# Self-attention maxima from tiles of 64 queries of two heads, and squares written in summing order, in a one-core decoder layer

## The chip, the cores and the metric

The kernel runs on one core of one Trainium2 chip. The metric is the device time of one execution in microseconds (us). Before the change the median of three runs is 736.92 us, from 735.76 to 737.23.

The engines are named as the profile names them: PE (TensorE: matrix products and transposes, with PEld for its weight loads), DVE (VectorE), ACT (ScalarE), POOL (GpSimd) and SP (SyncE, which issues the DMAs). Each engine works through its own list of instructions in order; semaphores tie the lists together.

## What is computed

One decoder layer on 16 samples of 256 tokens and 256 features: causal self-attention with 16 heads of 16 features that share one key and one value head, cross-attention with 16 heads and RMS-normalised queries and keys, and a feed-forward product with clipping. Each is added to its input and normalised. From the reference:

```python
q = qkv[..., :D].reshape(Bv, Tv, H, HEAD_D).transpose(0, 2, 1, 3)
k = qkv[..., D:D + HEAD_D]
v = qkv[..., D + HEAD_D:]
att = jnp.einsum('bhqd,bkd->bhqk', q, k) * scale
att = jnp.where(causal[None, None, :, :], att, -jnp.inf)
att = jax.nn.softmax(att, axis=-1)
...
x = _layernorm(x + _L0_attn_ref(x, L0_attn_w_attn, L0_attn_w_proj), axis=-1)
x = _layernorm(x + _L0_xattn_ref(x, ctx_1024, L0_xattn_Wq, L0_xattn_Wkv, L0_xattn_Wproj, L0_xattn_q_gamma, L0_xattn_k_gamma), axis=-1)
x = _layernorm(x + _L0_ffn_ref(x, L0_ffn_weights, L0_ffn_scale, L0_ffn_bias), axis=-1)
```

## The kernel before

**Samples and order.** The 16 samples go through a software pipeline. `ORDER` holds, for each engine, one turn of steps; `maxS:3@1` in turn i stands for part 3 of step maxS for sample i - 1. `program_of` unrolls 16 turns and more, and leaves out what has no sample, so that the first and last turns (the fill and the tail) are thinner. The order of work on an engine is that list and nothing else. Steps with S belong to self-attention, with X to cross-attention.

**One self-attention.** qS and kvS (lines 372 and 384) project the sample. Queries and keys are split into bfloat16 parts by ACT and DVE (qS, qMid, qRest, qLow and kHigh, kRest, kMid, kLow), and six DMAs on SP (qSstack, line 321) stack the query parts into `qaS`, 96 rows, so that a bfloat16 product gives a score of float32 quality. maxS (PE, `maxS_`, line 406) makes the scores for the row maxima alone, with queries on the partitions, in 12 tiles: eight of two heads with queries 128 to 255 against all 256 keys, four of four heads with queries 0 to 127 against keys 0 to 127. A last product with an identity (lines 419 and 425) adds -1e30 above the diagonal: 256 columns in a wide tile, 512 in a narrow one. DVE reduces each tile to maxima (lines 829 and 832) in `peakS`. mS (line 450) transposes the maxima; ACT and DVE write the negated maxima in two parts; SP copies them as rows 96 and 97 of `qaS` (line 334). qkS (lines 463 and 467) then makes 12 chunks of scores with keys on the partitions and the maximum already subtracted, ACT takes their exponential into `ptS0` and `ptS1` (line 702), POOL zeroes what lies above the diagonal (`mask`, line 1062, 6 a sample), and pvS (lines 499 and 503) multiplies with the values in two halves. otS, t1S, t2S, t3S evict, transpose, divide and project.

**One cross-attention** has the same steps (kv, kX, qX, stacks, 16 maxX tiles reduced at line 843, mX, 16 chunks qkX with expX, pvX in halves, t1X, t2X, t3X), without a mask. Its queries and keys are normalised first: ACT squares them (kSq and qSq, line 731) into `squares`, DVE sums 16 squares for each head (kSum and qSum, line 974), POOL takes the power -0.5 (rsK and rsQ, line 1075), DVE multiplies (kN and qN, line 985). Features lie as (half, feature of the head, head), so that the 16 features of a head are 8 elements apart.

**Banks.** PE writes into four work banks of PSUM in turn (`bank_turns`), three score banks, and one output bank for pvS and pvX. A step waits until the consumer of its bank's last use has drained it: DVE for maxS, maxX, t1, t3 and the rests, ACT for most others. So DVE can hold PE up four banks later.

**SP** issues in its own order: the three parts of kX and qX, mS's rows, store, ctx load (loadC), qS's parts, mX's rows, load of the next x (loadX), load of the residual (loadR).

## Time and profile before

| | |
|---|---|
| median of 3 runs | 736.92 us |
| profiled execution, device time | 737.28 us |
| its span, first to last instruction | 735.6 us |
| PE busy | 669.4 us (91%) |
| DVE busy | 578.1 us (79%) |
| ACT busy | 422.6 us (57%) |
| POOL busy | 331.5 us (45%) |
| granted PE clock, mean | 0.965 |
| maxS reductions on DVE (lines 829 and 832) | 128 x 677 ns and 64 x 681 ns |
| sums of squares on DVE (line 974) | 16 x 1086 ns and 16 x 1070 ns |

The shares are averages over a fill of some 100 us, a steady stretch in which the same 40 us repeat, and a tail of some 110 us with thinner turns. PE records overlap one another, so the cost of a step on PE is read from the start of one to the start of the next. A bracket at the end of a timeline row is idle time of that engine ahead of it, and who ended it.

### The profile page before, as it was taken

To read this page: it belongs to the slowest core of one execution; us is meant where nothing else is said; L and a number is where in the kernel's file an instruction comes from. 1 tells how busy PE (TensorE), PEld (TensorE's weight loads), DVE (VectorE), ACT (ScalarE), POOL (GpSimd) and SP (SyncE) were. 2 spreads that over 40 slices of the span, in tenths; PEclk is the share of its full clock that TensorE was granted. 3 is DMA by queue.
4 is the path that set the end of the run, shared out by engine and by line. 5 is a ranking of instruction groups with operands and counts; after the bars stand their busy time and mean duration, and the time that the engine had idled before them with its cause. 6 is when DMAs were issued, how large, how long until landed. Compare 5 with 4: busy or idle time off the path is not lost. (4 is left out here: it accounts for less than half of the span.)

```text
span 735.6 us, 15853 instructions
## 1 busy us (share of the span) xinstructions
PE 669.4 (91%) x5475; PEld 460.7 (63%) x5504; DVE 578.1 (79%) x1176; ACT 422.6 (57%) x849; POOL 331.5 (45%) x305
## 2 busy tenths in 40 slices
PE   5888899999999999999999999999999899968683
...
PEclk9899999999999999999999999999999999998677
...
DMA packets 64512, 58.33 MB, mean 79 GB/s; under 512 B 9136, under 2 KB 64176, under 8 KB 64432
## 3 DMA queue, kind: packets, MB, share of 16 engines
...
q14 instruction: 35, 0.29, 0.1%
...
## 5 line engine op out<-in xcount | busy, mean ns | idle before, releaser
L843 DVE TENSOR_REDUCE peakX<-work 128x2 f32<-128x512 f32 x256 | 158.5, 682 | 10.5 <-PE work L438 10.5
L710 ACT ACTIVATE ptX<-score 128x512 f32<-128x512 f32 x256 | 134.8, 613 | 23.1 <-PE score L479 23.1
L1062 POOL TENSOR_SCALAR_AFFINE_SELECT ptS<-ptS 128x512 f32<-128x512 f32 (+1 forms) x96 | 81.4, 864 | 114.5 <-ACT ptS L702 114.5
L702 ACT ACTIVATE ptS<-score 128x512 f32<-128x512 f32 x192 | 103.2, 605 | 6.0 <-PE score L463 5.9
L438 PE MATMUL work<-kaX,qaX 96*128 96x256 bf16 x512 | 89.1, 278 | 9.0 <-DVE peakX L843 7.1
L479 PE MATMUL score<-qaX,kaX 98*128 98x256 bf16 x512 | 85.3, 287 | 11.6 <-DMA qaX<-negX 10.5
L1075 POOL TENSOR_TENSOR q_rsq<-q_msq,halfpow 128x32 f32<-128x32 f32 x16 | 87.0, 5440 | 2.3
L829 DVE TENSOR_REDUCE peakS<-work 128x2 f32<-128x512 f32 x128 | 80.5, 677 | 9.7 <-PE work L419 9.6
L1075 POOL TENSOR_TENSOR k_rsq<-k_msq,halfpow 128x32 f32<-128x32 f32 x16 | 86.9, 5431 | 2.3
L1083 POOL COPY vaX<-kvraw 128x256 f32<-128x256 f32 x32 | 12.2, 408 | 150.2 <-PE out_bank L518 150.1
L438 PEld LDWEIGHTS work<-kaX,qaX 96*128 96x128 bf16 x512 | 43.9, 98 | 51.7 <-DVE peakX L843 21.6
L479 PEld LDWEIGHTS score<-qaX,kaX 98*128 98x128 bf16 x512 | 48.1, 100 | 29.6 <-DMA qaX<-negX 12.3
L518 PE MATMUL out_bank<-ptX,vaX 128*32 128x256 f32 x1024 | 63.2, 388 | 1.0 <-ACT otX L720 1.0
L1091 POOL TENSOR_SCALAR ve<-mv 128x2 f32<-128x2 f32 x48 | 15.4, 321 | 103.7 <-DVE mv L939 102.2
L369 PE MATMUL work<-wkvx,ctxT 128*128 128x512 f32 x128 | 61.7, 604 | 0.0
L417 PE MATMUL work<-kaS,qaS 96*128 96x256 bf16 x256 | 48.3, 273 | 6.5 <-DMA qaS<-partS 3.2
L625 ACT ACTIVATE kvraw<-work 128x512 f32<-128x512 f32 x32 | 19.1, 598 | 47.2 <-PE work L369 47.2
L518 PEld LDWEIGHTS out_bank<-ptX,vaX 128*32 128x32 f32 x1024 | 30.6, 111 | 24.6 <-ACT ptX L710 3.6
L463 PE MATMUL score<-qaS,kaS 98*128 98x512 bf16 x128 | 42.3, 386 | 3.1 <-ACT ptS L702 1.7
L832 DVE TENSOR_REDUCE peakS<-work 128x4 f32<-128x512 f32 x64 | 40.9, 681 | 0.1
L380 PE MATMUL work<-xT,waq 128*128 128x256 f32 x128 | 33.2, 406 | 6.2 <-DMA waq<-in_w_q 6.2
L945 DVE TENSOR_SCALAR x<-sum,mv,rstd 128x256 f32<-128x256 f32 x96 | 35.0, 407 | 4.6 <-POOL rstd L1096 4.6
...
## 6 DMA issues: line engine op xcount, KB each, us to landing
...
```

What stands on the lines that cost most here:

```text
L369: mm = pe.matmul(w[:, col:col + n], srcT[:, c, t * P:(t + 1) * P], weights[:, c, :], start=(c == 0), stop=(c == DC - 1))
L417: pe.matmul(w[:, j * T:(j + 1) * T], qaS[0:QK_ROWS, 2 * u + j, P:T], kaS[0:QK_ROWS, :], start=(j == 0), stop=False, skip_group_check=True)
L438: mm = pe.matmul(w[:, j * T:(j + 1) * T], qaX[0:QK_ROWS, h + j, t * P:(t + 1) * P], kaX[0:QK_ROWS, h + j, :], start=True, stop=True)
L463: pe.matmul(s[:, :], kaS[:, 0:P], qaS[:, h:h + 2, :], start=True, stop=True)\
L479: mm = pe.matmul(s[:, j * T:(j + 1) * T], kaX[:, h + j, kt * P:(kt + 1) * P], qaX[:, h + j, :], start=True, stop=True)
L518: mm = pe.matmul(out_bank[32 * j:32 * (j + 1), (g % 2) * T:(g % 2 + 1) * T], vaX[:, kt, h, :], ptX[:, kt, h, :], start=(kt == 0), stop=(kt ...
L702: act.activation(dst.rearrange("p h q -> p (h q)"), score_of(b, "S", c)[:, :], ACT.Exp, scale=SCALE)\
L710: act.activation(ptX[:, kt, h:h + 2, :].rearrange("p h q -> p (h q)"), score_of(b, "X", c)[:, :], ACT.Exp, scale=SCALE).then_inc(signal["e ...
L829: dve.tensor_reduce(top[:, 1, 2 * u:2 * u + 2], w[:, :].rearrange("p (h k) -> p h k", h=2), AX.X, ALU.max).then_inc(w.drained, 1)
L843: dve.tensor_reduce(top[:, t, h:h + 2], w[:, :].rearrange("p (h k) -> p h k", h=2), AX.X, ALU.max).then_inc(w.drained, 1)
L1062: pool.affine_select(out=pt, in_=pt, compare_op=ALU.is_ge, fill=0.0, base=0, pattern=[[0, heads], [1, P]], channel_multiplier=-1).then_inc ...
L1075: pool.tensor_tensor(rs[n][:, :], ms[n][:, :], halfpow[:, :], ALU.pow).then_inc(signal[n + "_rs"], 1)
```

## The change

**Tiles of the maxima.** The 256 queries are cut into four blocks of 64. A tile's 128 partitions hold 64 queries of two heads (`qaS` gets the layout head pair, block, head, query), and block i sees keys 0 to 64(i + 1) - 1 only. `MAX_TILES` lists 11 tiles: four of 2 x 256 columns, four of 2 x 192, two of 4 x 128, one of 8 x 64. The causal product now covers only the last 64 keys of each group (128, 128, 256 and 512 columns a tile), with `select`, an identity of 64 for each of two heads, as its weights. DVE reduces `n * keys` elements a tile. qS writes its projection in the new layout; qkS, expS, pvS and the masks address `ptS0` and `ptS1` by it; the mask's pattern has four dimensions.

**Squares.** ACT writes the square of each feature to (half, head, feature), so that DVE's sum reads neighbours; the write has a step of 16 elements.

**Orders.** Each engine's turn is written anew, cut at another place. Of what stands around the changed steps: PE has three maxS tiles ahead of qkX:0, t2S three score chunks earlier, pvX:0 ahead of qkX:12, qS ahead of mS and pvX:1, t1X:1 right behind t1X:0; ACT has otX:0 ahead of kXMid and expX:13, and qMid between q and qSq; DVE has stats2 ahead of kLow and aggr2 behind t1S:0; POOL has rsQ ahead of rstd2; SP has loadR, loadC, store and loadX behind mX.

```diff
--- before.py
+++ after.py
@@ -32,38 +32,45 @@
 NOUT = 1
 SELF_CHUNKS, CROSS_CHUNKS = 12, 16
-MAX_S, MAX_X = 12, 16
+QB = P // DC
+BLOCKS = T // QB
+MAX_TILES = tuple((i, x) for i in reversed(range(BLOCKS)) for x in range(0, HC, 512 // (QB * (i + 1))))
+MAX_S, MAX_X = len(MAX_TILES), 16
 ORDER = {
     "SP": """
-loadR@4 kXstack:0@5 kXstack:1@5 qXstack:0@5 kXstack:2@5 qXstack:1@5 qXstack:2@5 mS@3 store@8 weights:1@3 loadC@3
-qSstack:0@2 qSstack:1@2 qSstack:2@2 weights:0@2 mX@5 loadX
+kXstack:0@5 kXstack:1@5 qXstack:0@5 kXstack:2@5 qXstack:1@5 weights:1@3 qXstack:2@5 mS@3 qSstack:0@2 qSstack:1@2
+qSstack:2@2 weights:0@2 mX@5 loadR@3 loadC@3 store@7 loadX
 """,
     "PE": """
-qkX:11@5 qkX:12@5 maxS:8@2 x2T@6 qkX:13@5 maxS:9@2 qkX:14@5 qkX:15@5 pvX:0@5 qX@4 maxS:10@2 ffn@6 maxS:11@2 t3S@3 mS@2
-pvX:1@5 kv:0@3 qS t1X:0@5 kv:1@3 maxX:0@4 maxX:1@4 qkS:0@2 qkS:1@2 t1X:1@5 maxX:2@4 qkS:2@2 qkS:3@2 maxX:3@4 qkS:4@2
-t2X@5 maxX:4@4 maxX:5@4 qkS:5@2 qkS:6@2 maxX:6@4 t3X@5 qkS:7@2 qkS:8@2 maxX:7@4 qkS:9@2 maxX:8@4 maxX:9@4 maxX:10@4
-qkS:10@2 qkS:11@2 maxX:11@4 pvS:0@2 maxX:12@4 x1T@3 maxX:13@4 maxX:14@4 maxX:15@4 q@3 mX@4 kvS vT@1 kX@3 pvS:1@2
-maxS:0@1 maxS:1@1 qkX:0@4 qkX:1@4 qkX:2@4 maxS:2@1 t1S:0@2 maxS:3@1 qkX:3@4 qkX:4@4 qkX:5@4 maxS:4@1 t1S:1@2 qkX:6@4
-maxS:5@1 qkX:7@4 maxS:6@1 qkX:8@4 qkX:9@4 maxS:7@1 qkX:10@4 t2S@2
+maxS:0@2 maxS:1@2 maxS:2@2 qkX:0@5 qkX:1@5 qkX:2@5 maxS:3@2 t1S:0@3 qkX:3@5 maxS:4@2 qkX:4@5 t1S:1@3 qkX:5@5 qkX:6@5
+maxS:5@2 qkX:7@5 t2S@3 qkX:8@5 maxS:6@2 maxS:7@2 qkX:9@5 maxS:8@2 qkX:10@5 qkX:11@5 pvX:0@5 qkX:12@5 x2T@6 maxS:9@2
+qkX:13@5 qkX:14@5 qkX:15@5 maxS:10@2 qX@4 t3S@3 ffn@6 qS mS@2 pvX:1@5 kv:0@3 t1X:0@5 t1X:1@5 kv:1@3 maxX:0@4 qkS:0@2
+maxX:1@4 qkS:1@2 qkS:2@2 maxX:2@4 t2X@5 maxX:3@4 maxX:4@4 qkS:3@2 qkS:4@2 maxX:5@4 maxX:6@4 qkS:5@2 maxX:7@4 qkS:6@2
+t3X@5 qkS:7@2 qkS:8@2 maxX:8@4 maxX:9@4 maxX:10@4 qkS:9@2 qkS:10@2 maxX:11@4 qkS:11@2 maxX:12@4 pvS:0@2 x1T@3
+maxX:13@4 maxX:14@4 maxX:15@4 q@3 mX@4 kvS kX@3 vT@1 pvS:1@2
 """,
     "ACT": """
-expX:5@5 expX:6@5 expX:7@5 expX:8@5 expX:9@5 expX:10@5 expX:11@5 expX:12@5 expX:13@5 kXMid@4 x2T@6 t2S@3 expX:14@5
-kHigh@1 expX:15@5 qX@4 qXMid@4 otX:0@5 mS@2 otX:1@5 kv:0@3 qS kv:1@3 expS:0@2 expS:1@2 expS:2@2 expS:3@2 t2X@5
-expS:4@2 expS:5@2 kSq@3 expS:6@2 expS:7@2 expS:8@2 expS:9@2 x1T@3 expS:10@2 expS:11@2 kMid@1 qMid mX@4 q@3 otS:0@2
-qSq@3 kX@3 kvT vS@1 otS:1@2 expX:0@4 expX:1@4 expX:2@4 expX:3@4 expX:4@4
+kX@4 kvT@1 otS:1@3 vS@2 expX:0@5 expX:1@5 expX:2@5 expX:3@5 expX:4@5 expX:5@5 expX:6@5 expX:7@5 expX:8@5 expX:9@5
+expX:10@5 kHigh@1 expX:11@5 t2S@3 expX:12@5 x2T@6 otX:0@5 kXMid@4 qX@4 expX:13@5 expX:14@5 expX:15@5 qXMid@4 mS@2
+otX:1@5 qS kv:0@3 kv:1@3 expS:0@2 expS:1@2 expS:2@2 t2X@5 expS:3@2 expS:4@2 expS:5@2 kSq@3 expS:6@2 expS:7@2 expS:8@2
+x1T@3 expS:9@2 kMid@1 expS:10@2 expS:11@2 otS:0@2 mX@4 q@3 qMid qSq@3
 """,
     "DVE": """
-fClip@6 stats1@3 mS@2 setFfn@4 aggr1@3 fSum@6 stats3@6 kRest@1 qRest t1X:0@5 maxX:0@4 maxX:1@4 t1X:1@5 maxX:2@4
-maxX:3@4 maxX:4@4 maxX:5@4 maxX:6@4 kSum@3 setGamma@2 sum2@5 maxX:7@4 ln1@3 maxX:8@4 maxX:9@4 maxX:10@4 maxX:11@4
-maxX:12@4 maxX:13@4 maxX:14@4 maxX:15@4 kN@3 mX@4 kLow@1 stats2@5 aggr2@5 qSum@3 kXRest@3 aggr3@6 maxS:0@1 maxS:1@1
-maxS:2@1 t1S:0@2 ln2@5 maxS:3@1 maxS:4@1 t1S:1@2 maxS:5@1 maxS:6@1 maxS:7@1 qN@3 maxS:8@1 maxS:9@1 kXLow@3 ln3@6
-qXRest@3 fBias@5 maxS:10@1 maxS:11@1 qLow sum1@2 qXLow@3
+ln3@7 qN@4 maxS:7@2 maxS:8@2 maxS:9@2 kXLow@4 maxS:10@2 setGamma@3 qXRest@4 sum1@3 fBias@6 qXLow@4 fClip@6 qLow@1
+fSum@6 mS@2 stats1@3 qRest kRest@1 t1X:0@5 aggr1@3 setFfn@2 t1X:1@5 stats3@6 aggr3@6 maxX:0@4 maxX:1@4 maxX:2@4
+maxX:3@4 maxX:4@4 maxX:5@4 maxX:6@4 kSum@3 maxX:7@4 sum2@5 maxX:8@4 ln1@3 maxX:9@4 maxX:10@4 maxX:11@4 maxX:12@4
+maxX:13@4 maxX:14@4 maxX:15@4 kN@3 mX@4 stats2@5 kLow@1 qSum@3 kXRest@3 maxS:0@1 maxS:1@1 maxS:2@1 maxS:3@1 t1S:0@2
+aggr2@5 maxS:4@1 t1S:1@2 maxS:5@1 maxS:6@1 ln2@5
 """,
     "POOL": """
-vX:0@2 vX:1@2 rstd1@1 mask:0 mask:1 mask:2 rsK@1 mask:3 mask:4 mask:5 rstd2@3 rstd3@4 rsQ@1
+rstd1@1 mask:0 mask:1 mask:2 rsK@1 mask:3 mask:4 mask:5 rsQ@1 rstd2@3 vX:0@1 vX:1@1 rstd3@3
 """,
 }
...
@@ -135,8 +142,8 @@
             return es.enter_context(nc.semaphore(name))
         ident = sb("ident", [P, P])
-        identb = sb("identb", [P, P], BF16)
-        causal = sb("causal", [P, 4, P], BF16)
+        select = sb("select", [P, DC, QB], BF16)
+        causal = sb("causal", [P, QB], BF16)
         halfpow = sb("halfpow", [P, TT * H])
         waq = sb("waq", [P, DC, D])
         wakv = sb("wakv", [P, DC, P])
...
@@ -189,15 +196,16 @@
         restX = {n: sb(n + "_rest", [P, DC, T]) for n in "kq"}
         partX = {n: [sb(f"{n}_parts{j}", [P, PARTS, DC, T], BF16) for j in range(2)] for n in "kq"}
-        qaS = sb("qaS", [ROWS, H, T], BF16)
+        qaS = sb("qaS", [ROWS, HC, BLOCKS, DC * QB], BF16)
         kaS = sb("kaS", [ROWS, T], BF16)
         qaX = sb("qaX", [ROWS, H, T], BF16)
         kaX = sb("kaX", [ROWS, H, T], BF16)
         peak = {n: sb("peak" + n, [P, P]) for n in "SX"}
         neg = {n: sb("neg" + n, [TT * H, 2, P], BF16) for n in "SX"}
-        ptS0 = sb("ptS0", [P, H, T])
-        ptS1 = sb("ptS1", [P, H, P])
+        ptS0 = sb("ptS0", [P, HC, BLOCKS, DC, QB])
+        ptS1 = sb("ptS1", [P, HC, BLOCKS // 2, DC, QB])
         ptX = sb("ptX", [P, TT, H, T])
         vaS = sb("vaS", [P, TT, 2 * HD])
         vaX = sb("vaX", [P, TT, H, 2 * HD])
...
@@ -375,9 +382,12 @@
                 w = Use("qS", 0, b)
                 if w.n:
                     pe.wait_ge(w.drained, w.n)
+                blocks = w[:, :].rearrange("p (i m q) -> p i m q", m=DC, q=QB)
                 for m in range(DC):
                     for c in range(DC):
-                        mm = pe.matmul(w[:, m * T:(m + 1) * T], waq[:, c, m * P:(m + 1) * P], xT[b % 2][:, c, :],
+                        mm = pe.matmul(blocks[:, :, m, :], waq[:, c, m * P:(m + 1) * P],
+                                       xT[b % 2][:, c, :].rearrange("p (i q) -> p i q", q=QB),
                                        start=(c == 0), stop=(c == DC - 1))
                 mm.then_inc(w.filled, 1)
...
@@ -406,25 +416,23 @@
             def maxS_(b, u):
                 if u == 0:
                     if b == 0:
-                        pe.wait_ge(const_set, 7)
+                        pe.wait_ge(const_set, 6)
                     pe.wait_ge(signal["qS_stacked"], done(b, "qS_stacked"))
                     pe.wait_ge(signal["kS_low"], done(b, "kS_low"))
                 w = Use("maxS", u, b)
                 if w.n:
                     pe.wait_ge(w.drained, w.n)
-                if u < 8:
-                    for j in range(2):
-                        pe.matmul(w[:, j * T:(j + 1) * T], qaS[0:QK_ROWS, 2 * u + j, P:T], kaS[0:QK_ROWS, :],
-                                  start=(j == 0), stop=False, skip_group_check=True)
-                    mm = pe.matmul(w[:, :].rearrange("p (h k) -> p h k", h=2)[:, :, P:T], identb[:, :],
-                                   causal[:, 0:2, :], start=False, stop=True, skip_group_check=True)
-                else:
-                    for j in range(4):
-                        pe.matmul(w[:, j * P:(j + 1) * P], qaS[0:QK_ROWS, 4 * (u - 8) + j, 0:P], kaS[0:QK_ROWS, 0:P],
-                                  start=(j == 0), stop=False, skip_group_check=True)
-                    mm = pe.matmul(w[:, :], identb[:, :], causal[:, :, :].rearrange("p h k -> p (h k)"),
-                                   start=False, stop=True, skip_group_check=True)
-                mm.then_inc(w.filled, 1)
+                i, x = MAX_TILES[u]
+                keys = QB * (i + 1)
+                n = 512 // keys
+                for j in range(n):
+                    pe.matmul(w[:, j * keys:(j + 1) * keys], qaS[0:QK_ROWS, x + j, i, :], kaS[0:QK_ROWS, 0:keys],
+                              start=(j == 0), stop=False, skip_group_check=True)
+                pe.matmul(w[:, 0:n * keys].rearrange("p (j k) -> p j k", j=n)[:, :, keys - QB:keys],
+                          select[:, :, :].rearrange("p h q -> p (h q)"),
+                          causal[:, :].unsqueeze(1).to_broadcast([P, n, QB]), start=False, stop=True,
+                          skip_group_check=True).then_inc(w.filled, 1)
             def maxX_(b, u):
                 if u == 0:
...
@@ -496,13 +505,14 @@
                 out_bank = out_of(b, "S", half)
                 for n in range(2):
                     for j in range(4):
-                        pe.matmul(out_bank[32 * j:32 * (j + 1), n * T:(n + 1) * T], vaS[:, 0, :],
-                                  ptS0[:, 8 * half + 4 * n + j, :], start=(n == 0), stop=False, skip_group_check=True)
+                        x, y = 4 * half + 2 * n + j // DC, j % DC
+                        pe.matmul(out_bank[32 * j:32 * (j + 1), n * T:(n + 1) * T], vaS[:, 0, :], ptS0[:, x, :, y, :],
+                                  start=(n == 0), stop=False, skip_group_check=True)
                 for gg in range(2):
                     for j in range(4):
+                        x, y = 4 * half + 2 * gg + j // DC, j % DC
                         mm = pe.matmul(out_bank[32 * j:32 * (j + 1), gg * T + P:(gg + 1) * T], vaS[:, 1, :],
-                                       ptS1[:, 8 * half + 4 * gg + j, :], start=False, stop=True,
-                                       skip_group_check=True)
+                                       ptS1[:, x, :, y, :], start=False, stop=True, skip_group_check=True)
                 mm.then_inc(signal["pvS"], 1)
             def pvX(b, half):
...
@@ -728,7 +737,10 @@
                         act.wait_ge(source.drained, source.n + 1)
                     if b >= 1:
                         act.wait_ge(signal[n + "_ss"], done(b - 1, n + "_ss"))
-                    act.activation(squares[n][:, :, :], src, ACT.Square).then_inc(signal[n + "_sq"], 1)
+                    act.activation(squares[n][:, :, :].rearrange("p t (c h d) -> p (t c) d h", c=DC, d=HD),
+                                   src.rearrange("p t (c d h) -> p (t c) d h", c=DC, d=HD), ACT.Square)\
+                        .then_inc(signal[n + "_sq"], 1)
                 return emit
             def kX(b, k):
...
@@ -824,13 +836,12 @@
                     dve.wait_ge(last.filled, last.n + 1)
                 w = Use("maxS", u, b)
                 dve.wait_ge(w.filled, w.n + 1)
-                top = peak["S"][:, 0:TT * H].rearrange("p (h t) -> p t h", t=TT)
-                if u < 8:
-                    dve.tensor_reduce(top[:, 1, 2 * u:2 * u + 2], w[:, :].rearrange("p (h k) -> p h k", h=2),
-                                      AX.X, ALU.max).then_inc(w.drained, 1)
-                else:
-                    dve.tensor_reduce(top[:, 0, 4 * (u - 8):4 * (u - 8) + 4],
-                                      w[:, :].rearrange("p (h k) -> p h k", h=4), AX.X, ALU.max).then_inc(w.drained, 1)
+                i, x = MAX_TILES[u]
+                keys = QB * (i + 1)
+                n = 512 // keys
+                dve.tensor_reduce(peak["S"][:, 0:HC * BLOCKS].rearrange("p (x i) -> p i x", i=BLOCKS)[:, i, x:x + n],
+                                  w[:, 0:n * keys].rearrange("p (j k) -> p j k", j=n), AX.X, ALU.max)\
+                    .then_inc(w.drained, 1)
             def maxX_(b, u):
                 if u == 0 and b >= 1:
...
@@ -971,7 +982,7 @@
                     dve.wait_ge(signal[n + "_sq"], done(b, n + "_sq"))
                     if b >= 1:
                         dve.wait_ge(signal[n + "_ms"], done(b - 1, n + "_ms"))
-                    dve.tensor_reduce(ss[n][:, :].rearrange("p (a h) -> p a h", h=HC), squares[n][:, :, :].rearrange("p t (c d h) -> p (t c) h d", c=DC, d=HD), AX.X,
+                    dve.tensor_reduce(ss[n][:, :].rearrange("p (a h) -> p a h", h=HC), squares[n][:, :, :].rearrange("p t (c h d) -> p (t c) h d", c=DC, d=HD), AX.X,
                                       ALU.add).then_inc(signal[n + "_ss"], 1)
                 return emit
...
             def mask(b, n):
                 pool.wait_ge(signal["expS"], done(b, "expS", 2 * n + 2))
                 if n % 3 < 2:
                     g = 2 * (n // 3) + n % 3
-                    pt, heads = ptS0[:, 4 * g:4 * g + 4, 0:P], 4
+                    pt, pairs = ptS0[:, 2 * g:2 * g + 2, 0:BLOCKS // 2, :, :], 2
                 else:
-                    pt, heads = ptS1[:, 8 * (n // 3):8 * (n // 3) + 8, :], 8
+                    pt, pairs = ptS1[:, 4 * (n // 3):4 * (n // 3) + 4, :, :, :], 4
                 pool.affine_select(out=pt, in_=pt, compare_op=ALU.is_ge, fill=0.0, base=0,
-                                   pattern=[[0, heads], [1, P]], channel_multiplier=-1).then_inc(signal["maskedS"], 1)
+                                   pattern=[[0, pairs], [QB, BLOCKS // 2], [0, DC], [1, QB]], channel_multiplier=-1)\
+                    .then_inc(signal["maskedS"], 1)
...
```

Left out are the same re-addressing in the stacking DMAs, in qkS and in expS, and the making of `select` and `causal` on POOL with the numbers of their semaphore.

## Rows read from the trace of the kernel before

**Rows 1.** The page, engines over the span, then PE and its clock in 40 slices

```profile
PE 669.4 (91%) x5475; PEld 460.7 (63%) x5504; DVE 578.1 (79%) x1176; ACT 422.6 (57%) x849; POOL 331.5 (45%) x305
...
PE   5888899999999999999999999999999899968683
...
PEclk9899999999999999999999999999999999998677
```

**Rows 2.** Windows, one steady period: busy us of each engine, clock, DMA

```profile
302.25:342.68 40.43, 39.59 (x346) 28.46 (x345) 35.84 (x74) 26.35 (x53) 20.25 (x18) 1.00 0.32 87
```

**Rows 3.** Timeline of PE, two maxS tiles: start, us, line, operands, count

```profile
302.25 0.39 PE L417 MATMUL work<-kaS,qaS 96*128 96x256 bf16 x2
...
302.48 0.28 PE L419 MATMUL work<-causal,identb 128*128 128x256 bf16 x1
...
302.59 0.38 PE L417 MATMUL work<-kaS,qaS 96*128 96x256 bf16 x2
...
310.71 0.39 PE L423 MATMUL work<-kaS,qaS 96*128 96x128 bf16 x4
...
310.94 0.38 PE L425 MATMUL work<-causal,identb 128*128 128x512 bf16 x1
...
311.16 0.60 PE L479 MATMUL score<-qaX,kaX 98*128 98x256 bf16 x4
```

**Rows 4.** Groups by line and form: count, busy us, mean ns, idle before

```profile
L829 DVE TENSOR_REDUCE peakS<-work 128x2 f32<-128x512 f32 x128 | 80.5, 677 | 9.7 <-PE work L419 9.6
...
L1062 POOL TENSOR_SCALAR_AFFINE_SELECT ptS<-ptS 128x1024 f32<-128x1024 f32 x32 | 41.2, 1288 | 16.0 <-ACT ptS L702 16.0
...
L1062 POOL TENSOR_SCALAR_AFFINE_SELECT ptS<-ptS 128x512 f32<-128x512 f32 x64 | 41.0, 651 | 98.5 <-ACT ptS L702 98.5
...
L974 DVE TENSOR_REDUCE k_ssum<-k_squares 128x32 f32<-128x512 f32 x16 | 17.4, 1086 | 4.4 <-ACT k_squares L731 4.4
...
L731 ACT ACTIVATE k_squares<-kvraw 128x512 f32<-128x512 f32 x16 | 10.3, 645 | 0.0
```

**Rows 5.** Timeline of PE, the same period: waits, mX and pvS:1

```profile
307.40 0.39 PE L417 MATMUL work<-kaS,qaS 96*128 96x256 bf16 x2 [0.35 <-DVE peakS L829]
...
336.92 0.39 PE L438 MATMUL work<-kaX,qaX 96*128 96x256 bf16 x2 [0.16 <-DVE peakX L843]
...
339.47 0.27 PE L450 MATMUL work<-ident,peakX 128*128 128x128 f32 x1
...
341.24 1.07 PE L499 MATMUL out_bank<-ptS,vaS 128*32 128x256 f32 x16
```

**Rows 6.** Timeline of DVE, the same period: maxX tiles, then the sum of squares

```profile
328.50 3.07 DVE L843 TENSOR_REDUCE peakX<-work 128x2 f32<-128x512 f32 x5
...
331.54 1.09 DVE L974 TENSOR_REDUCE k_ssum<-k_squares 128x32 f32<-128x512 f32 x1
```

**Rows 7.** Timeline of ACT, the same period: the squares of k

```profile
330.86 0.64 ACT L731 ACTIVATE k_squares<-kvraw 128x512 f32<-128x512 f32 x1
```

**Rows 8.** Timeline of POOL, the same period: power, then masks 3 to 5

```profile
333.08 5.43 POOL L1075 TENSOR_TENSOR k_rsq<-k_msq,halfpow 128x32 f32<-128x32 f32 x1
...
338.47 2.72 POOL L1062 TENSOR_SCALAR_AFFINE_SELECT ptS<-ptS 128x512 f32<-128x512 f32 x3
```

**Rows 9.** Timeline of PE: mX of the first and of the fourteenth sample

```profile
98.44 0.27 PE L450 MATMUL work<-ident,peakX 128*128 128x128 f32 x1
...
621.31 0.27 PE L450 MATMUL work<-ident,peakX 128*128 128x128 f32 x1
```

**Rows 10.** Timeline of PE, the fill: first maxS tile and mS

```profile
16.37 0.38 PE L417 MATMUL work<-kaS,qaS 96*128 96x256 bf16 x2 [1.97 <-DMA qaS<-partS]
...
24.22 0.33 PE L450 MATMUL work<-ident,peakS 128*128 128x128 f32 x1 [1.78 <-DVE peakS L832]
```

**Rows 11.** Timeline of PE, the tail: last scores, then pvX:0

```profile
697.31 6.31 PE L479 MATMUL score<-qaX,kaX 98*128 98x256 bf16 x26 [3.28 <-DMA qaX<-negX]
...
705.69 2.91 PE L518 MATMUL out_bank<-ptX,vaX 128*32 128x256 f32 x32
```

More of the change, by code:

```diff
@@ L343, in _ @@
             run("SP", {"weights": load_weights, "loadX": load_x, "loadC": load_ctx, "loadR": load_res,
[L344 to L347 removed]
+                       "qSstack": stacking("qS", partS, Q_SLOTS, qaS[:, :, :, :].rearrange("r x i q -> r (x i q)"), "scoresS"),
+                       "kXstack": stacking("kX", partX["k"], K_SLOTS, kaX[:, :, :].rearrange("r h t -> r (h t)"), "scoresX"),
+                       "qXstack": stacking("qX", partX["q"], Q_SLOTS, qaX[:, :, :].rearrange("r h t -> r (h t)"), "scoresX"), "mS": max_rows("S", qaS[:, :, :, :].rearrange("r x i q -> r (x i) q")),
+                       "mX": max_rows("X", qaX[:, :, :].rearrange("r h (t q) -> r (h t) q", t=TT)), "store": store})
             for j in range(2):
```

55 lines of the change are left out of this document (26 added, 29 removed).

## The prediction

> **What bounds the kernel now.** I read the page first. TensorE (PE) is busy 91% of the span, VectorE (DVE) 79%; the row of slices shows PE at 9 tenths or more in all but one slice from the sixth to the thirty-fifth [rows 1], with a granted clock of 1.00, the level of 2.4 GHz [rows 2]. So the middle of the run is one steady pipeline, and the two ends are something else. The table by windows makes the middle exact: from one sample's first maximum tile to the next sample's there are 40.43 us, and PE works 39.59 of them, DVE 35.84, ScalarE (ACT) 26.35, GpSimd (POOL) 20.25 [rows 2]. Only 0.84 us of a period is PE idle. Next I read PE's timeline of that period for what one tile costs and for where the idle time lies: 0.35 us ahead of one maxS tile and 0.16 us ahead of one maxX tile, both released by DVE [rows 5]. Last, DVE, ACT and POOL in the same period, for chains that stand just behind PE. The first transpose of the cross maxima (mX) is at 98.44 us and the fourteenth at 621.31 us [rows 9]: 13 periods of 40.22 us, and each of them holds one sample's 12 maxS tiles. Three further samples' maxS lie in the fill; the tail has none.
>
> **The maxS tiles on PE.** A matmul record overlaps its successor, so I price a step by start to start. A wide tile goes from 302.25 to 302.59: two products of 256 columns in 0.23 us, the causal product of 256 columns in 0.11. A narrow one has four products of 128 columns in 0.23 and a causal product of 512 columns in 0.22 [rows 3]. Eight wide and four narrow tiles make 8 x 0.34 + 4 x 0.45 = 4.52 us. After, per sample:
> - four tiles of 2 x 256 columns with a causal product of 128: 0.23 + 0.06 = 0.29 each, 1.15;
> - four of 2 x 192 with 128: three quarters of 0.23, + 0.06 = 0.23 each, 0.92;
> - two of 4 x 128 with 256: 0.34 each, 0.68;
> - one of 8 x 64 with 512. No row has 64 columns with fresh weights. From below it is half of a 128-column step (0.029), from above a whole one (0.0575). I take the upper end, since each product still loads 128 columns of weights as in the 128-column row: 8 x 0.0575 + 0.22 = 0.68.
>
> That is 3.43 us, 1.09 less. With the lower end it is 1.32 less; if 192 columns cost what 256 do, 0.86 less. All of it lies on the engine that sets the period.
>
> The rows give 0.0575 us for a 128-column product with its own weights [rows 3]. The Trainium skill ("TensorE: Matmul & The Clock Gate", Back-to-back issue gap) gives about 81 ns for such a pair in a sustained stream, which speaks against many small tiles; by that price, an estimate, the 24 products of up to 128 columns would cost some 0.55 us more per sample and the result would come out near 724 us. The row doesn't agree, and the sum goes by the row; what stays open are the 64-column products, which have a rival of their own below.
>
> **DVE.** The reductions run at 0.61 us each (five from 328.50 to 331.54) [rows 6]; the average record is 677 ns [rows 4]. Twelve become eleven, and four of these read 384 instead of 512 elements: between 0.46 (by elements) and 0.61, I take 0.48. 7.32 becomes 6.19 us, 1.1 less. The sums of squares take 1086 ns for 512 elements read with a step of 8 elements; a reduction of 512 neighbouring elements takes 677 [rows 4]. Two per period save up to 0.8 us together, from below 0. DVE then has about 33.9 us of work in a period of 39, so it is not the bound; its use is that it releases PE's banks earlier.
>
> **ACT.** The two squares are 645 ns now [rows 4] and will write with a step of 16 elements. No row shows ACT writing so. Bounds: 0, and +0.41 us, what the strided read costs DVE; a small gain can't be excluded, and I take +0.1. ACT has 14 us to spare per period, but k's square has a place in a chain. It ends at 331.50 [rows 7], the sum of squares starts at 331.54 [rows 6], POOL's power runs from 333.08 for 5.43 us, masks 3 to 5 from 338.47 for 2.72 [rows 8], to 341.19, and pvS:1 starts on PE at 341.24 [rows 5]. So this chain is level with PE already. The sum gives it 0.4, the square takes up to 0.4 back.
>
> The strided sum is slower by 409 ns for the same number of elements [rows 4]. The Trainium skill ("SBUF — State Buffer", Door 1: The DMA port swizzle) says that accesses are fast within a 16-byte line and that each crossing to a new line is penalised. Steps of 32 bytes on the read agree with that; the same rule would price the new write, with 64 bytes per step, at the upper end, which leaves this chain where it was.
>
> **POOL.** The masks keep their elements (512 at 651 ns, 1024 at 1288 [rows 4]) but get a pattern of four dimensions where it was two. No row has one. From below 0 or slightly less (a mask's tile is now contiguous); from above unknown, the nearest hint being that cost goes with elements (1288 is 1.98 x 651). I take 0; three masks stand in the chain above.
>
> **Layout.** qS writes and qkS, pvS read the same columns in blocks of 64; the stacking DMAs and the 32 rows of negS keep their count and size. I price these at nothing; what would show otherwise is a longer step.
>
> **The orders.** The lags, once rotated, are the same. What moves: (1) pvX:0 four score chunks earlier; (2) qS ahead of mS and pvX:1; (3) t1X:1 to directly behind t1X:0; (4) three maxS tiles instead of two ahead of qkX:0; (5) on SP, loadR and loadC go behind mX, and the store just ahead of loadX. For (4): from mX to qkX:0 the chain over ACT, DVE, SP and the DMA takes 0.33 + 3.28 = 3.6 us when nothing else is there [rows 11]; mX is at 339.47 [rows 5], and the next first tile, one period after 302.25 [rows 3], at 342.68: 3.2 us, so with 2 x 0.34 behind it the scores come due 0.3 us after the rows land; three tiles of 0.29 make that 0.5. For (5): each load has over 10 us until its use, so nothing; without that cover it would be one landing of about 3 us. Against the order stands t2S, which waits for DVE's work on t1S:1: before, five score chunks (two products of 256 columns, 0.23 us) and three wide tiles lie between the two on PE, 2.1 us; after, three chunks and a tile of 0.23, 0.9 us. That is 1.2 us less lead, and up to that much new wait; everything on PE behind t2S would be late by it. For it: less DVE work in front of maxX, where PE waits now. I let these cancel: the idle 0.84 stays. Bounds: all of it goes (-0.84), or 1.2 more comes.
>
> **Ends.** In the fill the first maxS stretch lasts from 16.37 to mS at 24.22, with 1.78 us of waiting for DVE [rows 10]: 1.1 less. But qS now stands ahead of mS, so the first sample may gain nothing. Three samples: 1.1 to 3.4, I take 2.5. In the tail ACT sets the pace of the last scores, 26 matmuls (13 chunks) in 6.31 us, 0.485 a chunk; then pvX:0 takes 2.91 us by itself [rows 11]. Four chunks earlier, some 1.5 us of it lies beside the exponentials, in the last two to three samples: 0 to 6, I take 4.
>
> **Sum.** 13 x 1.1 = 14.3, + 2.5 + 4 = 20.8 us. The profiled execution took 737.28 us (span 735.6; the median is 736.92, so 0.4 less). 737.28 - 20.8 = 716.5.
>
> **Rivals.**
> - *The saved time comes back as waits.* The chain to pvS:1 and the wait of t2S hold the period at 40.2, and only the ends gain: 737.28 - 6.5 = 730.8. For it: POOL releases pvS:1 at 341.19 already. Against: that chain begins with maxX, which itself starts earlier when PE is faster, and kSum gets shorter.
> - *The idle time goes too.* 13 x (1.1 + 0.84) + 6.5 = 31.7: 705.6. For it: DVE loses 2 us of work, and all of PE's visible waits are for DVE.
> - *Slower: the masks.* If the four-dimensional pattern doubles a mask, masks 3 to 5 add 2.72 us to a chain that is level with PE, in 13 periods: 716.5 + 35 = 752. It decides from about 60% more per mask (20.8/13 = 1.6 us). Nothing in the profile shows it; the pattern is unseen.
> - *The small products are dearer.* At twice the 128-column step, 0.115 us, the eight of 64 columns add 0.46 us a sample: 13 x 0.46 = 6, so 722.5. For it: their streams are too short to cover a weight load. Against: 128 columns cover one with nothing to spare to be seen [rows 3].
> - *It does nothing measurable*: the new waits of t2S (1.2) eat the period's gain (1.1) and the ends give nothing, 737.
>
> **Chances.** Forecast (711 to 722) 0.50; small products dearer (722 to 724) 0.05; saved time back as waits (724 to 735) 0.14; idle gone (700 to 711) 0.19; masks 0.08; nothing 0.04. So faster by over 0.2% 0.88, within 0.2% (about what a measurement of this kernel can tell) 0.04, slower 0.08. The range from 704.5 to 730 takes in the second price of each unknown on PE (720 and 713) and most of the two neighbouring cases.
>
> **What would show it.** Right: periods of about 39.1 us; maxS products totalling 3.4 us a sample; a k and q sum near 0.68; PE idle still below 1 us a period. Wrong: masks longer than 0.65 and 1.29; squares above 1 us; waits of t2S for onS or of pvS for masks that add up to 1 us; a tail that has not shortened; 64-column products spaced above 0.06 us.

## The result and the profile after

The changed kernel takes 723.91 us (median of four runs, 723.06 to 727.3) against 736.69: a ratio of 0.9828, 95% interval 0.9802 to 0.9853, 12.8 us less. Forecast were 716.5 us, 20.8 less than the profiled execution of before; 723.9 lies inside the range given (704.5 to 730), but above the 711 to 722 that the forecast had for itself. The profiled execution took 723.18 us (span 721.5), 14.1 less than that of before. The page after, engines and clock:

```profile
PE 654.3 (91%) x5488; PEld 447.3 (62%) x5488; DVE 547.3 (76%) x1160; ACT 428.9 (59%) x849; POOL 331.3 (46%) x306
...
PEclk9698999999999999999999999999999999997675
```

DVE has 31 us less to do [rows 1], PE 15, ACT 6 more. PE's share is 91% as before: it is still the bound. The timeline of PE after, mX of the first and of the fourteenth sample, and the window of one steady period from first maxS tile to first maxS tile:

```profile
97.24 0.27 PE L458 MATMUL work<-ident,peakX 128*128 128x128 f32 x1
...
607.39 0.27 PE L458 MATMUL work<-ident,peakX 128*128 128x128 f32 x1
```

```profile
297.49:337.01 39.52, 38.62 (x348) 27.64 (x344) 33.92 (x73) 26.68 (x53) 20.19 (x18) 1.00 0.32 89
```

With [rows 2] and [rows 9] the span divides into the three stretches of the sum:

| stretch | before | after | saved | forecast |
|---|---|---|---|---|
| to the first mX | 98.44 | 97.24 | 1.2 | 2.5 |
| 13 periods | 522.87 | 510.15 | 12.7 | 14.3 |
| fourteenth mX to the end | 114.3 | 114.1 | 0.2 | 4 |

So the 13 periods gave most of what was asked of them, the two ends did not. The tiles themselves, on PE's timeline (start, duration, line, operands, count), one of each kind with the row behind it:

```profile
297.49 0.39 PE L429 MATMUL work<-kaS,qaS 96*128 96x256 bf16 x2
297.71 0.22 PE L432 MATMUL work<-causal,select 128*128 128x128 bf16 x1
297.77 0.38 PE L429 MATMUL work<-kaS,qaS 96*128 96x256 bf16 x2
...
303.16 0.33 PE L429 MATMUL work<-kaS,qaS 96*128 96x192 bf16 x2
303.32 0.22 PE L432 MATMUL work<-causal,select 128*128 128x128 bf16 x1
303.38 0.33 PE L429 MATMUL work<-kaS,qaS 96*128 96x192 bf16 x2
...
303.83 0.39 PE L429 MATMUL work<-kaS,qaS 96*128 96x128 bf16 x4
304.05 0.27 PE L432 MATMUL work<-causal,select 128*128 128x256 bf16 x1
304.17 0.60 PE L488 MATMUL score<-qaX,kaX 98*128 98x256 bf16 x4
...
308.22 0.40 PE L429 MATMUL work<-kaS,qaS 96*128 96x64 bf16 x8
308.46 0.38 PE L432 MATMUL work<-causal,select 128*128 128x512 bf16 x1
308.68 0.60 PE L366 MATMUL work<-ident,q_normed 128*128 128x128 f32 x4
```

From start to start: 0.28, 0.22, 0.34 and 0.46 us. Four, four, two and one of them make 3.14 us, 1.38 less than the 4.52 of the sum. With every tile of the two periods added up, start to start, it is 4.48 us before and 3.23 after, so 1.25 less. Eight products of 64 columns took 0.24 us, 30 ns each: half of a 128-column step, as their columns have it. PE thus won about 1.25 us a sample, and the period shows 0.91. The waits took the rest, some 0.3 us. The idle time of the windows hides most of that (0.84 us before, 39.52 - 38.62 = 0.90 after). A record goes on while its successor could already start, so a bracket shows less than the whole wait; and the records of two causal products are missing in the period before, which leaves 0.06 us of idle time each that is none. The same timeline has the waits (idle time ahead of a step in brackets), and one row of DVE's timeline shows what ended the first:

```profile
296.05 1.07 PE L509 MATMUL out_bank<-ptS,vaS 128*32 128x256 f32 x16
...
302.47 0.63 PE L366 MATMUL work<-ident,onS 128*128 128x128 f32 x4 [0.53 <-issue]
```

```profile
301.95 0.42 DVE L878 TENSOR_TENSOR onS<-work,rdenS 128x256 f32<-128x256 f32 x1
```

t2S waits 0.53 us for the second half of onS, which DVE ends at 302.37; from start to start it is 0.70, since the two products ahead of it start at 301.55 and take 0.22. The waits of before, 0.35 ahead of a maxS and 0.16 and 0.20 ahead of two maxX tiles ([rows 5] has the first two), are down to 0.18, ahead of a maxX tile alone. And pvS:1 starts at 296.05, while by the spacing of the two transposes ahead of it (from 295.56, 0.11 each) it could have started at 295.78: 0.27 us, which no bracket shows.

The groups by line and form after, for what [rows 4] shows of before:

```profile
L1077 POOL TENSOR_SCALAR_AFFINE_SELECT ptS<-ptS 128x512 f32<-128x512 f32 x64 | 44.3, 701 | 29.9 <-ACT ptS L711 28.7
L1077 POOL TENSOR_SCALAR_AFFINE_SELECT ptS<-ptS 128x1024 f32<-128x1024 f32 x32 | 43.4, 1357 | 5.4 <-ACT ptS L711 5.4
...
L842 DVE TENSOR_REDUCE peakS<-work 128x2 f32<-128x384 f32 x64 | 34.7, 547 | 10.7 <-PE work L432 10.7
...
L741 ACT ACTIVATE k_squares<-kvraw 128x512 f32<-128x512 f32 x16 | 18.2, 1139 | 0.0
...
L985 DVE TENSOR_REDUCE k_ssum<-k_squares 128x32 f32<-128x512 f32 x16 | 11.0, 686 | 12.8 <-ACT k_squares L741 12.7
```

The sum of squares costs 400 ns less, the square 494 ns more; a mask 50 and 69 ns more; a reduction of 384 elements 130 ns less than one of 512.

### The profile page after: what moved, and what is told of

Read it like the earlier page. It is cut to its first block and busy times, and to the rows that moved or that the text cites. A ratio compares the mean times of both kernels' runs of the same rounds, so it can differ in the third digit from the quotient of the medians.

```text
span 721.5 us, 15836 instructions
## 1 busy us (share of the span) xinstructions
PE 654.3 (91%) x5488; PEld 447.3 (62%) x5488; DVE 547.3 (76%) x1160; ACT 428.9 (59%) x849; POOL 331.3 (46%) x306
## 5 line engine op out<-in xcount | busy, mean ns | idle before, releaser
L842 DVE TENSOR_REDUCE peakS<-work 128x2 f32<-128x512 f32 (+3 forms) x176 | 105.6, 635 | 25.7 <-PE work L432 25.6
L711 ACT ACTIVATE ptS<-score 128x512 f32<-128x512 f32 x192 | 105.0, 619 | 7.0 <-PE score L471 6.9
L1077 POOL TENSOR_SCALAR_AFFINE_SELECT ptS<-ptS 128x512 f32<-128x512 f32 (+1 forms) x96 | 87.1, 920 | 35.3 <-ACT ptS L711 34.1
L1107 POOL TENSOR_SCALAR ve<-mv 128x2 f32<-128x2 f32 x48 | 10.5, 220 | 129.6 <-DVE mv L950 129.6
L528 PE MATMUL out_bank<-ptX,vaX 128*32 128x256 f32 x1024 | 65.3, 398 | 0.9 <-ACT ptX L719 0.9
L429 PE MATMUL work<-kaS,qaS 96*128 96x64 bf16 (+3 forms) x512 | 61.3, 236 | 3.3 <-DMA qaS<-partS 3.3
L488 PEld LDWEIGHTS score<-qaX,kaX 98*128 98x128 bf16 x512 | 44.5, 99 | 27.7 <-ACT ptX L719 8.7
L471 PE MATMUL score<-qaS,kaS 98*128 98x512 bf16 x128 | 45.3, 400 | 5.6 <-DMA qaS<-negS 4.2
L429 PEld LDWEIGHTS work<-kaS,qaS 96*128 96x128 bf16 x512 | 36.7, 99 | 12.3 <-issue 5.8
L432 PE MATMUL work<-causal,select 128*128 128x128 bf16 (+2 forms) x176 | 43.7, 249 | 0.0
```

Of the source, the lines that this page charges most:

```text
L429: pe.matmul(w[:, j * keys:(j + 1) * keys], qaS[0:QK_ROWS, x + j, i, :], kaS[0:QK_ROWS, 0:keys], start=(j == 0), stop=False, skip_group_che ...
L471: pe.matmul(s[:, :], kaS[:, 0:P], qaS[:, x, :, :].rearrange("r i q -> r (i q)"), start=True, stop=True)\
L488: mm = pe.matmul(s[:, j * T:(j + 1) * T], kaX[:, h + j, kt * P:(kt + 1) * P], qaX[:, h + j, :], start=True, stop=True)
L528: mm = pe.matmul(out_bank[32 * j:32 * (j + 1), (g % 2) * T:(g % 2 + 1) * T], vaX[:, kt, h, :], ptX[:, kt, h, :], start=(kt == 0), stop=(kt ...
L711: act.activation(dst, score_of(b, "S", c)[:, :], ACT.Exp, scale=SCALE)\
L842: dve.tensor_reduce(peak["S"][:, 0:HC * BLOCKS].rearrange("p (x i) -> p i x", i=BLOCKS)[:, i, x:x + n], w[:, 0:n * keys].rearrange("p (j k ...
```

## Experiments

All were made from the changed kernel or the one before; the table gives for each the first mX, the mean of the 13 periods, the stretch from the fourteenth mX to the end (all three from the profiled execution, us), the median and the ratio to the kernel before.

| kernel | first mX | period | end | median | ratio (95%) |
|---|---|---|---|---|---|
| before | 98.4 | 40.22 | 114.3 | 736.69 | |
| changed | 97.2 | 39.24 | 114.1 | 723.91 | 0.983 (0.980 to 0.985) |
| e1 tiles, old orders | 95.4 | 39.44 | 116.0 | 724.65 | 0.983 (0.978 to 0.987) |
| e2 old squares | 97.7 | 39.28 | 117.0 | 727.01 | 0.985 (0.982 to 0.989) |
| e3 pvX:0 back | 97.3 | 41.00 | 122.3 | 755.56 | 1.021 (1.013 to 1.029) |
| e4 t2S later | 98.2 | 38.87 | 115.2 | 721.01 | 0.977 (0.974 to 0.981) |
| e5 = e4 + tail | 96.2 | 38.90 | 113.4 | 718.86 | 0.976 (0.974 to 0.978) |
| e6 = e4 + early square | 96.6 | 39.26 | 114.1 | 723.45 | 0.982 (0.980 to 0.984) |
| e7 = e4 + mS first | 95.0 | 38.91 | 114.9 | 717.78 | 0.974 (0.971 to 0.976) |
| e8 squares alone | 98.9 | 40.14 | 112.5 | 736.35 | 0.999 (0.997 to 1.001) |
| e9 = e4 + tail + mS first | 95.9 | 38.81 | 114.2 | 715.56 | 0.969 (0.967 to 0.972) |
| e10 changed, again | 98.2 | 39.27 | 115.0 | 725.17 | 0.983 (0.980 to 0.986) |

The two executions of the changed kernel (second and last row) show how far a single trace can be trusted: 0.03 us in the mean period, but 1.0 in the fill and 0.9 in the end, where the granted clock differs from one execution to the next (1.00 and 0.96 in the turn behind the fourteenth mX). Where the text says steady part, it means the length that comes most often among the 13 (39.52 us in the changed kernel, 40.43 before); the mean has the others in it too.

**e1: the tiles without the orders.** The changed kernel with `ORDER` as before, less one place on PE and the same (maxS:11) on DVE:

```diff
-qkX:11@5 qkX:12@5 maxS:8@2 x2T@6 ... maxS:10@2 ffn@6 maxS:11@2 t3S@3 mS@2
+qkX:11@5 qkX:12@5 maxS:8@2 x2T@6 ... maxS:10@2 ffn@6 t3S@3 mS@2
```

> The changed kernel's tiles, layout and squares with the orders of the kernel before (its twelfth maxS place dropped). Theory 1, the tiles carry the gain: PE's maxS products take 3.2 instead of 4.5 us a sample, the old waits (0.84 us idle a period) stay, and the tail is that of before (114 us from the fourteenth mX to the end): periods of 39.0 to 39.4 us, 719 to 722 us in all, as fast as the changed kernel or faster. Theory 2, the new orders carry a good part: periods of 39.8 or more, 727 or more.

724.65 us, periods of 39.42 in the steady part. The period is what theory 1 asked for (39.0 to 39.4, just missed); the time is not, by 2.6 us, most of it in the end stretch, 116.0 us where the same orders had 114.3 before; why is open (two executions of one kernel differ by 0.9 there). The new orders bring nothing that the comparison of the times can show: the mean period is 0.2 us shorter with them, the fill 1.9 us longer. PE's waits over the 13 periods show two large effects behind that, which nearly cancel. The first row is e1's wait of the cross scores for mX's rows, the second the same in the changed kernel, the third the changed kernel's wait of t2S (in all us, times, longest us):

```profile
PE score L488 <- DMA qaX<-negX: 5.9, 6, 1.3
...
PE score L488 <- DMA qaX<-negX: 0.8, 2, 0.5
...
PE work L366 <- issue: 6.2, 13, 0.6
```

Before the change the wait for mX's rows was 4.1 us, in e10 it is 1.7: so PE waits less for them in the new orders. These put three maxS tiles ahead of qkX:0 instead of two; that it is the third tile, and not the new order of SP, no run separates. The gain in time comes with tiles and squares, and e8 below leaves nothing of it to the squares (the tiles without the squares, in the old orders, were not run).

**e2: the old squares.** In the changed kernel:

```diff
-                    act.activation(squares[n][:, :, :].rearrange("p t (c h d) -> p (t c) d h", c=DC, d=HD),
-                                   src.rearrange("p t (c d h) -> p (t c) d h", c=DC, d=HD), ACT.Square)\
-                        .then_inc(signal[n + "_sq"], 1)
+                    act.activation(squares[n][:, :, :], src, ACT.Square).then_inc(signal[n + "_sq"], 1)
```

and `(c h d)` back to `(c d h)` in the sum.

> The changed kernel with the squares written and read as before. Theory 1, an even trade: ACT's square of k is 0.5 us shorter and DVE's sum 0.4 us longer, so the power on POOL starts within 0.2 us of where it did: periods of 39.4 to 39.6, 722 to 725 us, with DVE busier by 0.8 us a period. Theory 2, the slow strided write is what holds pvS:1 up and eats the gain: that wait (0.27 us) goes and the period falls by 0.3 or more: 720 or less.

Periods of 39.28 on the mean against 39.24, and 39.63 against 39.52 in the steady part: near an even trade, and no sign of theory 2. The 727.01 us lie above both; the end stretch has 117.0 us. Its turn from the fourteenth to the fifteenth mX takes 36.58 us at a granted clock of 0.95, where the changed kernel had 34.53 at 1.00 in its profiled execution; other kernels with the new tiles and squares had 35.5 to 36.2 at 0.95 or 0.96 (e4, e5, e9, e10). So at most 0.4 to 1.1 us of that turn can be the squares', and whether they are is open.

**e8: the squares alone,** in the kernel before, the same lines the other way.

> The kernel before with only the squares changed: written by ACT with a step of 16 elements, read by DVE as neighbours. Theory 1, an even trade in the chain to pvS:1: the square 0.45 to 0.5 us longer, the sum 0.4 us shorter: periods of 40.3 to 40.6, 735 to 738.5 us. Theory 2, DVE's 0.8 us a period count, since PE waits only for DVE: periods of 40.0 or less, 732 or less.

0.999 (0.997 to 1.001), mean periods of 40.14 against 40.22: by the time, theory 1. But the steady period is 40.08 us against 40.43, near theory 2 and not theory 1's 40.3 to 40.6: the wait of a maxS tile for DVE (0.35 us, 2.7 in the 13 periods before) has gone. PE's wait for mX's rows grew from 4.1 to 5.4 us in the 13 periods, and the time shows nothing of the rest. So DVE's 0.8 us do count a little in the steady part, and the longer square doesn't take all of it back.

**e3: pvX:0 back behind the last chunk.**

```diff
-qkX:11@5 pvX:0@5 qkX:12@5 ... qkX:15@5 maxS:10@2 qX@4
+qkX:11@5 qkX:12@5 ... qkX:15@5 pvX:0@5 maxS:10@2 qX@4
-x2T@6 otX:0@5 kXMid@4 qX@4 expX:13@5 expX:14@5 expX:15@5 qXMid@4 mS@2
+x2T@6 kXMid@4 expX:13@5 expX:14@5 expX:15@5 qX@4 qXMid@4 otX:0@5 mS@2
```

> The changed kernel with pvX:0 behind the last score chunk again on PE, and otX:0 behind qXMid on ACT. Theory 1, pvX:0 in front of the last four chunks costs in the tail what it was to give: the last chunk, and with it the stacking DMAs, come 2 to 3 us earlier in the turn of the last sample but one, ACT no longer idles 3.1 us there; periods stay at 39.5; 721 to 722 us. Theory 2, the place of pvX:0 doesn't matter to the tail: 724. Theory 3, the steady part needs it early: periods above 39.7, 727 or more.

755.56 us, 4% more than the changed kernel: theory 3, and far beyond its bound; the end stretch is longer too. The timeline of PE of e3 shows where a period loses:

```profile
312.81 0.91 PE L488 MATMUL score<-qaX,kaX 98*128 98x256 bf16 x6
...
315.24 0.63 PE L366 MATMUL work<-ident,x 128*128 128x128 f32 x4 [1.52 <-ACT onTS L625]
```

x2T takes the bank that t2S used, four bank uses earlier. ACT drains that one (step t2S) behind expX:11, and without the 1.9 us of pvX:0 PE is there too early. In the new order pvX:0 is cover: it keeps PE busy while ACT catches up. e3 moved steps of two engines in every turn, so what it says of the tail is mixed with that; e5 asks it by itself.

**e4: t2S later.**

```diff
-t2S@3 qkX:8@5 maxS:6@2 maxS:7@2
+qkX:8@5 maxS:6@2 t2S@3 maxS:7@2
```

> The changed kernel with t2S one score chunk and one maxS tile later on PE. Theory 1, t2S's wait of 0.53 us for DVE's t1S:1 sets the period: it goes, periods of 39.0 to 39.2, 718 to 720 us. Theory 2, PE then only reaches pvS:1 earlier and waits there for POOL's masks, which hang on a chain that t2S has no part in: the wait at pvS:1 grows from 0.27 us by the same amount, 723 to 724 us.

721.01 us, periods of 39.08 in the steady part instead of 39.52: theory 1 by the period, with the time 1 us above its 718 to 720. PE's timeline of e4, with the wait of t2S gone and that of pvS:1 as it was:

```profile
294.80 1.07 PE L509 MATMUL out_bank<-ptS,vaS 128*32 128x256 f32 x16 [0.27 <-POOL ptS L1077]
...
301.03 0.22 PE L432 MATMUL work<-causal,select 128*128 128x128 bf16 x1
301.22 0.63 PE L366 MATMUL work<-ident,onS 128*128 128x128 f32 x4
```

0.44 us come back, and the steady period is now 40.43 - 39.08 = 1.35 us shorter than before: about what the tiles had won on PE (1.25).

**e5: pvX:0 late in the last two turns only** (on e4), by moving two items when the turns are unrolled:

```diff
+LATE_TURN = 19
+LATE = {"PE": ((("pvX", 0), ("qX", 0)),), "ACT": ((("otX", 0), ("qXMid", 0)),)}
...
+        if i >= LATE_TURN:
+            for moved, behind in LATE.get(engine, ()):
+                item = next(s for s in steps if s[:2] == moved)
+                steps.remove(item)
+                steps.insert(next(n for n, s in enumerate(steps) if s[:2] == behind) + 1, item)
```

> The kernel with t2S later, and in the last two turns alone pvX:0 back behind the last score chunk and qX, with otX:0 behind qXMid on ACT. Theory 1, early pvX:0 delays the last chunks and the stacking DMAs behind them in the thin turns: from the fourteenth mX to the end it takes 1.5 to 3 us less than with t2S later alone (115.2 us), 718 to 719.5 us in all. Theory 2, the tail goes by ACT's exponentials and by what PE has to do anyway, wherever pvX:0 stands: 114.5 to 116 us, 721.

Periods as in e4 (38.90), end stretch 113.4 instead of 115.2: theory 1 by its numbers, 1.8 us, twice what two executions of one kernel differ by (0.9); the medians differ by some 2 us, and no run of e5 is as slow as the fastest of e4. The timelines of PE tell the mechanism, of the changed kernel first, then of e5:

```profile
645.45 0.83 PE L488 MATMUL score<-qaX,kaX 98*128 98x256 bf16 x6 [2.44 <-DMA qaX<-negX]
646.53 4.53 PE L488 MATMUL score<-qaX,kaX 98*128 98x256 bf16 x18 [0.25 <-ACT ptX L719]
650.99 3.63 PE L528 MATMUL out_bank<-ptX,vaX 128*32 128x256 f32 x32
654.55 0.39 PE L488 MATMUL score<-qaX,kaX 98*128 98x256 bf16 x2
654.78 0.60 PE L366 MATMUL work<-ident,x 128*128 128x128 f32 x4
655.22 0.82 PE L488 MATMUL score<-qaX,kaX 98*128 98x256 bf16 x6
```

```profile
641.08 0.83 PE L501 MATMUL score<-qaX,kaX 98*128 98x256 bf16 x6 [2.82 <-DMA qaX<-negX]
642.16 5.01 PE L501 MATMUL score<-qaX,kaX 98*128 98x256 bf16 x20 [0.25 <-ACT ptX L732]
648.29 1.12 PE L379 MATMUL work<-ident,x 128*128 128x128 f32 x4 [1.11 <-DVE x L969]
649.20 1.49 PE L501 MATMUL score<-qaX,kaX 98*128 98x256 bf16 x6
```

From the first chunk to the end of the last it takes 10.6 us with pvX:0 between them (in e4 too) and 9.6 without. ACT's timeline of the changed kernel shows the hole: its thirteenth exponential waits for PE.

```profile
654.98 0.60 ACT L719 ACTIVATE ptX<-score 128x512 f32<-128x512 f32 x1 [3.11 <-PE score L488]
```

The stacking DMAs of the next sample wait for the last chunk: SP issues them from 656.07, 10.6 us after the first chunk, and from 650.71 in e5, 9.6 after it. That is 1.0 of the 1.7 us by which this turn, from the fifteenth to the sixteenth mX, is shorter than in e4 (36.75 and 35.02); the rest wasn't traced to a step.

**e6: k's square earlier** (on e4).

```diff
-t2X@5 expS:3@2 expS:4@2 expS:5@2 kSq@3
+t2X@5 kSq@3 expS:3@2 expS:4@2 expS:5@2
```

> The kernel with t2S later, and k's square three exponentials earlier on ACT. Theory 1, square, sum, power and masks are the chain that ends at pvS:1: kSum no longer waits 0.54 us for the square, the wait of pvS:1 (0.27 us) goes, periods fall from 39.08 to 38.8 or less, 717 to 718 us. Theory 2, the three exponentials come 1 us later and hold up the scores and masks 0 and 1 instead: periods of 39.1 or more, 721 or more.

Periods of 39.53 in the steady part, 723.45 us: theory 2. PE now waits 0.54 us for an exponential, and POOL's timeline of e6 shows why the power gains nothing: it stands behind masks 1 and 2, and these now wait for ACT.

```profile
324.23 0.68 POOL L1077 TENSOR_SCALAR_AFFINE_SELECT ptS<-ptS 128x512 f32<-128x512 f32 x1 [0.98 <-ACT ptS L711]
325.20 1.19 POOL L1077 TENSOR_SCALAR_AFFINE_SELECT ptS<-ptS 128x1024 f32<-128x1024 f32 x1 [0.29 <-ACT ptS L711]
326.47 0.22 POOL L1086 TENSOR_SCALAR k_msq<-k_ssum 128x32 f32<-128x32 f32 x1
326.83 5.43 POOL L1091 TENSOR_TENSOR k_rsq<-k_msq,halfpow 128x32 f32<-128x32 f32 x1
```

**e7: mS ahead of qS** (on e4).

```diff
-ffn@6 qS mS@2 pvX:1@5
+ffn@6 mS@2 qS pvX:1@5
```

> The kernel with t2S later, and mS ahead of qS on PE again. Theory 1, qS ahead of mS is what took the gain from the first samples: the first mX comes at 96.0 to 96.8 instead of 98.2 us, the steady periods stay, 719 to 720 us. Theory 2, the fill goes by DMAs and exponentials: first mX at 97.5 or later, 721.

717.78 us, first mX at 95.0, periods as in e4: theory 1, and past its numbers. In the changed kernel the first sample's mS comes behind qS, which waits for its input:

```profile
21.07 0.38 PE L432 MATMUL work<-causal,select 128*128 128x512 bf16 x1
22.21 1.99 PE L389 MATMUL work<-xT,waq 128*128 128x256 f32 x8 [0.77 <-DMA xT<-in_xT]
24.05 0.27 PE L458 MATMUL work<-ident,peakS 128*128 128x128 f32 x1
```

Its maxima were done 1 us earlier than before the change, and mS stands at 24.05 against 24.22 [rows 10]. The seven executions with qS first have their first mX between 96.2 and 98.2 us, the three with the new tiles and mS first (e1, e7, e9) between 95.0 and 95.9. The granted clock of this stretch goes with it (0.88 to 0.90 in the seven, 0.91 to 0.95 in the three), and how much of the gain is the clock's isn't separated.

**e9 and e10: the three edits together, and the changed kernel again.**

> The changed kernel with the three edits that helped by themselves: t2S later, mS ahead of qS, and pvX:0 back behind qX in the last two turns. Theory 1, they lie in three different places (steady part, fill, tail) and add up: periods of 39.1, first mX near 95 us, 113 to 114 us from the fourteenth mX to the end, 714 to 717 us in all. Theory 2, what one saves another waits for: 718 or more.

> The changed kernel itself, for a comparison on the same chip: 722 to 726 us, periods of 39.5, first mX between 96 and 98 us (its spread in the fill shows what a single execution can tell there).

e9 takes 715.56 us, 0.969 (0.967 to 0.972) of before and 9.6 us less than the changed kernel beside it (725.17). Theory 1 by the time: periods of 39.09 in the steady part, first mX at 95.9, and 114.2 at the end, where 113 to 114 had been expected. e10's 725.17 us and its periods came as expected. e9 is faster than the kernel before and the changed one.

## Why the prediction was right, and where not

**Right:** PE is the bound, the tiles pay on it in every sample, and most of the gain comes from the 13 periods (12.7 of 14.1 us; forecast 14.3 of 20.8). e1 and e8 together show that the time comes with the tiles. That 723.9 us falls into the 722 to 724 of the dearer small products (chance 0.05) is luck: the products were cheaper than in the sum, as the prices below show. Of the prediction's own signs of being wrong, three came: masks longer than 0.65 and 1.29 us, squares above 1 us, and a tail that has not shortened.

**The tail, 4 us forecast, 0.2 measured,** is the term that missed most, 3.8 of the 6.7 us between 20.8 and 14.1. The step that failed is "some 1.5 us of it lies beside the exponentials". Only three score banks lie between PE and ACT, so the exponentials that pvX:0 could run beside are the three already filled; it took 3.6 us there, at a granted clock that had fallen (0.81 on the mean of that turn), and ACT then stood idle for 3.11. The step also overlooked who waits for the last chunk: the stacking DMAs, and behind them the next sample's maxX. By turns, the stretch from the fourteenth mX to the end went from 36.47, 35.92 and 41.90 us to 34.53, 36.57 and 43.01. Its one gain is in part luck: it came at a granted clock of 1.00 (0.95 before), and e10 took 35.88 us there at 0.96. The last of the three ran at 0.62 (0.71 before), and its 1.1 us were not traced to a step.

**The orders' waits.** The step that failed is "I let these cancel: the idle 0.84 stays". By the windows it did stay (0.84 in [rows 2], 0.90 after). By the starts the waits grew by some 0.3 us: PE's own saving, 1.25, was a little larger than the 1.09 of the sum, and the period won 0.91, since t2S took 0.53 in nearly every period by its bracket and 0.70 by its start. That wait was named, with up to 1.2 us; e4 shows it and gets 0.44 back. Nor is the wait for mX's rows in the sum: by its working the scores come due 0.3 us behind the rows, but before the change PE waited 4.1 us for them, in four of the 13 periods. That fell to 0.8 us (1.7 in e10), and the mean period won 0.98 where the steady one won 0.91.

**The fill, 2.5 forecast, 1.2 measured.** "The first sample may gain nothing" held. That the second keeps its 1.1 didn't: its mS, behind qS too, is at 50.13 us where it stood at 49.26, and its first scores come only 0.4 us earlier (54.09 against 54.53).

**Prices.** 64-column products: I took the upper end, 0.0575 us; the lower, 0.03, holds. The rival of dearer small products falls with that, and so does the price of the Trainium skill ("TensorE: Matmul & The Clock Gate", Back-to-back issue gap), some 81 ns for a pair of load and product at 128 columns: the trace has 30 ns for 64 columns and 57 for 128. By that price, an estimate, the prediction came near 724 us; that the measured time did too is luck. 384 elements on DVE: 130 ns less, as I took it. ACT's strided square: I took +0.1 us; it is +0.49 for k and, from 615 to 1064 ns, +0.45 for q, past my upper end. Here the Trainium skill ("SBUF — State Buffer", Door 1: The DMA port swizzle), by which each step to a new 16-byte line is penalised, agrees with the trace, on ACT's write as on DVE's read. By it the edit is an even trade, and e2 and e8 find one in the time, within their intervals. Masks: +50 and +69 ns, not double; in e2, with the same pattern, they were 766 and 1261 ns, so the pattern is not all of it. That rival falls.
